# Expert stage of an attention-and-MoE kernel: token lists from a rank table, another order of the gathers, eight result slots, and fc2 products 512 and 256 wide

### What does this kernel compute?

```python
# x: (128, 64, 256) -> 8192 tokens of D = 256, E = 8 experts, DD = 1024 hidden, k_cap = 1024
# ... layer norm, qkv, attention of 64 tokens with 16 heads, output product, residual ...
tok = x.reshape(-1, d)
gate = jax.nn.softmax(tok @ Wgate.T, axis=-1)
k_cap = bs // E
vals, idx = jax.lax.top_k(gate.T, k_cap)          # each expert takes its 1024 best tokens
idx_flat = idx.T.reshape(-1)
w = vals.T
g = _ln(tok[idx_flat], mlp_g, mlp_b).reshape(k_cap, E, d)
y = jnp.einsum('ked,ehd->keh', g, fc1s) + b1s
y = jax.nn.gelu(y, approximate=True)
y = jnp.einsum('keh,edh->ked', y, fc2s) + b2s
y = y * w[..., None]
tok = tok.at[idx_flat].add(y.reshape(-1, d))
```

### What was edited?

- The lists: instead of a slot for every pair of token and expert, VectorE makes a table of running counts inside each tile of 128 tokens (one scan), and TensorE turns it into a table of differences. For an expert, 8 products of 2 columns and 8 of 128 columns look up, for each of its 1024 slots, the tile and the counts in it, and VectorE counts the lane with 8 operations that read PSUM. They stand after the second fc1 group of the expert before. GpSimd's `hits` and VectorE's `hot` operations are gone.
- GpSimd gathers the next expert's rows ahead of its splits of fc2 and fc1 weights.
- There are eight result slots instead of four. ScalarE writes bias times gate into a slot, and VectorE adds two PSUM halves to it, each times the gate.
- In fc2, `y_hi` meets both parts of the weights in one product of 512 columns; `y_lo` meets the high part in one of 256.
- ScalarE makes the high parts of the fc2 weights after fc1 groups 0 to 3, not 1, 3, 5 and 7. The loop over experts has a hint for its back edge. One wait at the end of stage A is for another semaphore. The constants grow from 3 to 6 blocks of 128 columns, and so does the table of ids.

```diff
-                    pe.wait_ge(sub_done, 2 * t + 4 if live(t + 1) else 2 * t + 2)
+                    if live(t + 1):
+                        pe.wait_ge(sub_done, 2 * t + 4)
+                    else:
+                        pe.wait_ge(olo_done, 2 * t)
...
-    SLOTS = 4
+    SLOTS = CH
...
+        f2_both = a("f2_both", [P, MB, 2, D], F32R)
...
+            with nc.Fori(1, E // 2 - 1, engines=(eng.engine,), hint_back_edge=True) as j:
...
             def gather(e, r):
                 pool.wait_ge(idx_done, e + 1)
                 need(pool, res_done, CH * (e - 1))
+                need(pool, grow_full, UNITS * KD * e)
                 waited((CH + 1) * e - CH)
                 for c in range(CH):
                     nc.gpsimd.indirect_dma_start(
                         rows[:, r, c, :], None, tokx, bass.IndirectOffsetOnAxis(ap=idx[:, r, c:c + 1], axis=0)
                     ).then_inc(got[c], 16)
 
-            def step(e, r, more):
+            def step(e, r, j, more):
+                if more:
+                    gather(e + 1, 1 - r)
                 split_f2(e)
                 if more:
-                    gather(e + 1, 1 - r)
                     split_f1(e + 1)
-                    if not (isinstance(e, int) and e + 2 >= E):
-                        hits(e + 2)
...
-            marks = ((over, over_n, ALU.is_gt), (level, level_n, ALU.is_equal))
-            for mark, _, op in marks:
-                nc.vector.tensor_scalar(mark, seg[:], cand[:, 0:1].bitcast(F32), None, op).then_inc(marks_done, 1)
-            for k, (mark, ranks, _) in enumerate(marks):
-                dve.wait_ge(marks_done, k + 1)
-                nc.vector.tensor_tensor_scan(ranks, mark, mark, 0.0, ALU.add, ALU.max).then_inc(scan_done, 1)
+            level_of = cand[:, 0:1].bitcast(F32)
+            nc.vector.tensor_scalar(level, seg[:], level_of, None, ALU.is_equal).then_inc(marks_done, 1)
+            dve.wait_ge(marks_done, 1)
+            nc.vector.tensor_tensor_scan(level_n, level, level, 0.0, ALU.add, ALU.max).then_inc(scan_done, 1)
+            nc.vector.tensor_scalar(over, seg[:], level_of, 0.0, ALU.is_gt, ALU.add, accum_out=before[:, 2:3])\
...
+            dve.wait_ge(fits_done, 1)
+            dve.wait_ge(marks_done, 2)
+            nc.vector.tensor_tensor(chosen, chosen, over, ALU.add).then_inc(chosen_done, 1)
+
+            dve.wait_ge(lane_full, 1)
+            nc.vector.tensor_copy(chosenT[:].rearrange("p q (h t g) -> p q h t g", h=2, g=SEG),
+                                  tr_bank[1][:].rearrange("p (g t q h) -> p q h t g", g=SEG, q=EP, h=2)).then_inc(lane_done, 1)
+            dve.wait_ge(tile_full, 1)
+            nc.vector.tensor_tensor_scan(rank, run_on, tr_bank[0][:], 0.0, ALU.mult, ALU.add).then_inc(rank_done, 1)
+            dve.wait_ge(rank_done, 1)
+            nc.vector.tensor_copy(tiles_n[:], rank.rearrange("p (q n) -> p q n", n=P)[:, :, P - 1]).then_inc(tiles_done, 1)
+            nc.vector.tensor_copy(rank_bf[:].rearrange("p q n -> p (q n)"), rank).then_inc(rank_done, 1)
+            dve.wait_ge(start_full, 1)
+            nc.vector.tensor_tensor(starts[:], sel_bank[:, 4:4 + EP].unsqueeze(2).broadcast_to((P, EP, 2)),
+                                    halves.unsqueeze(1).broadcast_to((P, EP, 2)), ALU.add).then_inc(starts_done, 1)
+            nc.vector.tensor_copy(look[:, :, P], sel_bank[:, 4 + EP:4 + 2 * EP]).then_inc(look_done, 1)
+            nc.vector.tensor_copy(look[:, :, P + 1], tile_up).then_inc(look_done, 1)
...
+            def begin(e, r, j):
+
+                need(dve, listed, 2 * (e - 1))
+                nc.vector.tensor_scalar(begun[:, r, :], slot_id, starts[:, j, r:r + 1] if isinstance(j, int) else
+                                        starts[:, bass.ds(j, 1), r:r + 1].rearrange("p q h -> p (q h)"), None,
+                                        ALU.is_ge).then_inc(begun_done, 1)
+
+            def tokens(e, r, half):
+
+                base = base_bank[:, 0:2 * CH].rearrange("p (c k) -> p c k", k=2)
+                dve.wait_ge(listed, 2 * e + half + 1)
+                if half == 0:
+                    need(dve, lane_found, CH * e)
+                    need(dve, idx_done, e)
+                    nc.vector.tensor_tensor(want[:], slot_no, base[:, :, 0], ALU.subtract).then_inc(want_done, 1)
+                    dve.wait_ge(want_done, e + 1)
+                for c in range(half * CU, (half + 1) * CU):
+                    nc.vector.tensor_scalar(lane_mark[:, c, :], row_bank[half][:, (c % CU) * P:(c % CU + 1) * P], want[:, c:c + 1],
+                                            0.0, ALU.is_lt, ALU.add, accum_out=lane_n[:, c:c + 1]).then_inc(lane_found, 1)
+                if half == 1:
+                    all_added(dve, e - 1)
+                    dve.wait_ge(lane_found, CH * (e + 1))
+                    nc.vector.tensor_tensor(idx[:, r, :], lane_n[:], base[:, :, 1], ALU.add).then_inc(idx_done, 1)
...
             def result(e, r, c):
 
                 s = c % SLOTS
+                weight = rows[:, r, c, bass.ds(e + D, 1)]
                 dve.wait_ge(fc2_full, CH * e + c + 1)
-                need(dve, added[s], 16 * (e * (CH // SLOTS) + c // SLOTS))
-                nc.vector.tensor_tensor(res[:, s, :], fc2_bank[c % 2][:, 0:D], b2_sb[:, bass.ds(e * D, D)],
-                                        ALU.add).then_inc(bias_done, 1)
                 dve.wait_ge(bias_done, CH * e + c + 1)
-                nc.vector.tensor_scalar_mul(res[:, s, :], res[:, s, :], rows[:, r, c, bass.ds(e + D, 1)])\
-                  .then_inc(res_done, 1)
-
-            def step(e, r, more):
+                nc.vector.scalar_tensor_tensor(res[:, s, :], fc2_bank[c % 2][:, D:2 * D], weight, res[:, s, :],
+                                               ALU.mult, ALU.add).then_inc(side_done, 1)
+                dve.wait_ge(side_done, CH * e + c + 1)
+                nc.vector.scalar_tensor_tensor(res[:, s, :], fc2_bank[c % 2][:, 0:D], weight, res[:, s, :],
+                                               ALU.mult, ALU.add).then_inc(res_done, 1)
...
+                    if more and n == LIST_AT + 1:
+                        tokens(e + 1, 1 - r, 0)
+                        tokens(e + 1, 1 - r, 1)
+                    if more and n == CH and not (isinstance(e, int) and e + 2 >= E):
+                        begin(e + 2, r, j + 1)
...
+                s = c % SLOTS
+                need(act, added[s], 16 * (e * (CH // SLOTS) + c // SLOTS))
+                nc.scalar.activation(res[:, s, :], b2_sb[:, bass.ds(e * D, D)], ACT.Copy,
+                                     scale=rows[:, r, c, bass.ds(e + D, 1)]).then_inc(bias_done, 1)
...
-                        split_f2(e, n // 2)
+                    if n < PIECES:
+                        split_f2(e, n)
...
+            for q in range(EP):
+                last = nc.tensor.transpose(tr_bank[0][:, q * P:(q + 1) * P], chosenT[:, q, :], ident)
+            last.then_inc(tile_full, 1)
...
+            nc.tensor.matmul(sel_bank[:], step_bf[:], rank_bf[:].rearrange("p q n -> p (q n)"), start=True, stop=True)\
+              .then_inc(look_full, 1)
+
+            def lists(e, r, j):
+
+                pe.wait_ge(begun_done, e + 1)
+                if isinstance(e, int) and e == 0:
+                    pe.wait_ge(look_done, 3)
+                need(pe, res_done, CH * (e - 1))
+                need(pe, idx_done, e)
+                rows_of = look[:, j, :] if isinstance(j, int) else look[:, bass.ds(j, 1), :].rearrange("p q n -> p (q n)")
+                for c in range(CH):
+                    nc.tensor.matmul(base_bank[:, 2 * c:2 * c + 2], begun[:, r, c * P:(c + 1) * P], rows_of[:, P:P + 2],
+                                     start=True, stop=True)
+                for c in range(CH):
+                    last = nc.tensor.matmul(row_bank[c // CU][:, (c % CU) * P:(c % CU + 1) * P],
+                                            begun[:, r, c * P:(c + 1) * P], rows_of[:, 0:P], start=True, stop=True)
+                    if c % CU == CU - 1:
+                        last.then_inc(listed, 1)
...
+            def fc2(e, c, more):
                 if c == 0:
...
+                    pe.wait_ge(idx_done, e + 2)
+                rows_c = slice(c * P, (c + 1) * P)
                 for m in range(MB):
-                    cut = slice(m * D, (m + 1) * D)
-                    for h, w in ((y_hi, f2_hi), (y_hi, f2_lo), (y_lo, f2_hi)):
-                        last = nc.tensor.matmul(fc2_bank[c % 2][:, 0:D], h[:, m, c * P:(c + 1) * P], w[:, cut],
-                                                start=i == 0, stop=i == 3 * MB - 1)
-                        i += 1
+                    both = f2_both[:, m, :, :].rearrange("p h d -> p (h d)")
+                    if m:
+                        nc.tensor.matmul(fc2_bank[c % 2][:, 0:D], y_lo[:, m, rows_c], f2_both[:, m, 0, :],
+                                         start=False, stop=False)
```

(194 more changed lines are left out.)

56 lines of the change are left out of this document (27 added, 29 removed).

### Where does the old version spend its time?

How to read it: one execution, slowest core, us unless ns; L and a number is a source line. 1 busy time by engine, 2 the same in 40 slices (tenths; PEclk the granted TensorE clock), 3 DMA queues, 4 the chain that set the end, 5 groups by cost and what they waited for, 6 DMA issues and landing times. The chain is left out here.

```text
span 1698.1 us, 49338 instructions
## 1 busy us (share of the span) xinstructions
PE 1584.7 (93%) x17136; PEld 1373.3 (81%) x17136; DVE 1348.9 (79%) x2854; ACT 1063.8 (63%) x2219; POOL 963.3 (57%) x1601
## 2 busy tenths in 40 slices
PE   4999999999999999999999999975549999999998
PEld 3788888888888888888888888865438888888897
DVE  7988988888988989898898888863967567676753
ACT  3777777777777767777777777762006553466453
POOL 5856565655556565655556565542136666766673
PEclk9999999999999999999999999996559999999999
DMA  4001010101101010101101010001202343433332
GB/s 145 20 14 37 27 39 28 39 27 31 35 27 40 27 40 26 40 27 33 33 27 40 27 39 24 21 30 52 79 26 82 70 86 65 95 84 67 55 76 25
DMA packets 56728, 76.75 MB, mean 45 GB/s; under 512 B 8160, under 2 KB 50400, under 8 KB 54496
## 3 DMA queue, kind: packets, MB, share of 16 engines
q1 hardware_dynamic: 44256, 56.92, 10.3%
q0 software_dynamic: 12288, 17.05, 6.3%
HBM read 48.51 MB, written 25.43 MB: 44 GB/s over the span
## 5 line engine op out<-in xcount | busy, mean ns | idle before, releaser
L337 POOL TENSOR_TENSOR prob<-prob,p_inv 128x512 f32<-128x512 f32 x128 | 135.2, 1057 | 395.4 <-DVE p_inv L495 395.4
L769 PE MATMUL bank<-w_hi,h_hi 128*128 128x512 f32 x768 | 330.9, 431 | 6.9 <-POOL w_lo L297 3.2
L769 PE MATMUL bank<-w_lo,h_hi 128*128 128x512 f32 x768 | 306.0, 398 | 0.0
L769 PE MATMUL bank<-w_hi,h_lo 128*128 128x512 f32 x768 | 305.3, 398 | 0.0
L349 POOL TENSOR_TENSOR raw<-raw,rstd 128x512 f32<-128x512 f32 x256 | 262.3, 1056 | 5.0
L666 ACT COPY pT<-bank 64x256 f32<-64x256 f32 x512 | 187.6, 367 | 48.4 <-PE bank L822 42.2
L647 ACT ACTIVATE sq<-raw 128x512 f32<-128x512 f32 x256 | 160.8, 628 | 42.9 <-DVE ss L466 26.1
L458 DVE COPY raw<-bank 128x512 f32<-128x512 f32 x256 | 175.1, 686 | 11.9 <-PE bank L769 9.6
L769 PEld LDWEIGHTS bank<-w_hi,h_hi 128*128 128x128 f32 x768 | 146.0, 190 | 39.3 <-POOL w_lo L297 3.6
L769 PEld LDWEIGHTS bank<-w_hi,h_lo 128*128 128x128 f32 x768 | 145.7, 190 | 34.8
L466 DVE TENSOR_REDUCE ss<-sq 128x8 f32<-128x512 f32 x256 | 166.5, 671 | 0.3 <-ACT sq L647 0.3
(11 more groups left out here) (150 smaller groups left out, 4329.1 us busy)
## 6 DMA issues: line engine op xcount, KB each, us to landing
tokx<-row SPq DMA_DIRECT2D x64, 132.0 KB, 1.8
xs<-in_x SPq DMA_DIRECT2D x64, 128.0 KB, 2.1
xr<-in_x SPq DMA_DIRECT2D x64, 128.0 KB, 2.2
out_x<-tok SPq DMA_DIRECT2D x64, 128.0 KB, 2.0
f_raw<-in_fc1T SPq DMA_DIRECT2D x8, 1024.0 KB
f_raw<-in_fc2T SPq DMA_DIRECT2D x8, 1024.0 KB, 4.9
raw<-in_wqkvT SPq DMA_DIRECT2D x4, 512.0 KB, 5.3
v_sb<-in_wqkvT SPq DMA_DIRECT2D x2, 512.0 KB, 7.3
```

The costliest lines, as they stand in the source:

```text
L337: nc.gpsimd.tensor_tensor(part, part, p_inv[:, half, :].unsqueeze(2).broadcast_to((P, HB, SEQ)), ALU.mult).then_inc(prob_done, 1)
L769: last = nc.tensor.matmul(qkv_bank[b % 3][:], hh[:, r, k, :], ww[:, k, cut], start=n == 0, stop=n == 3 * KD - 1)
```

### What were the times without the change?

| what | before |
|---|---|
| median of 3 runs | 1697.81 us (1697.37 to 1700.48) |
| the profiled execution's own time, its span | 1700.06 us, 1698.1 us |
| busy: PE, PEld, DVE, ACT, POOL | 1584.7, 1373.3, 1348.9, 1063.8, 963.3 us |
| fc1 product L1390, 128x512, x768 | 394 to 417 ns each |
| fc2 product L1405, 128x256, x1536 | 283 to 291 ns each |
| ACT gelu L1304 x128, high part L1309 x128 | 689 ns, 621 ns each |
| DVE result, bias L1227 x64, weight L1230 x64 | 423 ns, 1074 ns each |
| POOL gather L1074 x64, adding store L1089 x64 | 1018 ns, 1614 ns each |

### What happened to the run time?

Change in run time: -0.92%.

The changed kernel took 1683.72 us (median of 4 runs, 1679.32 to 1685.63) against 1698.55 us for the kernel before (1697.37 to 1700.48): ratio 0.9908, 95% interval 0.9886 to 0.993. It is faster, by 15 us or 0.9%, where 39 us were forecast, and outside the range of 1646 to 1674 us. The profiled execution took 1679.32 us, its span is 1677.5 us, against 1698.1 us before.

A forecast was written before the change was run, and what follows sets the result against it. The prediction took TensorE to bound the expert stage, busy 51.60 of 51.60 us in expert 1. Its terms, 21 (lists) + 5 (fc2) + 13 (loop experts) + 2 (expert 0) - 2, made 39 us, so 1659 us, range 1646 to 1674.

The forecast's parts named there:

- the strongest way to a slower kernel: GpSimd, expert stage: eight gathers at 1.25 us and a 5.03 us split stand ahead of fc2; slower given chance 0.02.
- row numbers held up by the previous expert's stores: GpSimd's gathers: if row numbers come late, waiting for those stores, PE waits for fc2 low parts in seven experts.
- 12 us each: Late row numbers: PE waits 12 us in each of seven experts, and the time would be about 1743 us.
- The lists and the wide fc2: Expert stage: cheaper lists save 3 us, seven times, 21; fc2's wide products save 0.08 us a chunk, 5 in all.
- The fc2 form alone: fc2: eight products each of 512 and 256 columns take 2.79 us a chunk, not 2.87; 5 us in all.
- The loop experts: Results reading PSUM in both operations, without GpSimd's hits: 3 to 4 us back in each of four experts, 13 in all.
- The first list: Building it: second transposes and one table product more in series, but no one-hot operands; 1 us more.
- expert 0, 2 us less beside the lists: Expert 0: some 2 us back from the new result form and the absence of GpSimd's hits.
- The last expert: Expert 7: no list gain, as that counts seven times; only fc2's 0.08 us a chunk.
- the four early high parts: ScalarE, first four fc1 groups: 689 + 621 ns a group nearly PE's 1.38 us; list gain cut from 3.6 to 3 us.
- Stage A: Larger constants and the wait in stage A: 1 us at most, either way.

### Why was the prediction wrong?

**The step that failed is the order on GpSimd**, where the eight gathers of the next expert's rows now stand ahead of the split that makes the low parts of this expert's fc2 weights. The forecast named it as the strongest way to a slower kernel and gave it no term in the sum of 39 us. It had the two durations that make the cost, eight gathers at 1.25 us and a split of 5.03 us, and did not set them against the length of the new fc1 stage. That length it could have had: 16 groups of 1.38 us and 1.3 us of list products are 23.3 us, and 23.1 were measured. In the changed kernel GpSimd starts on the row numbers 9.9 us into an expert, the gathers end at 21.1 and the split at 26.1 us; fc2 waits 3 us (in expert 0 1.2 us). The forecast's condition for this, row numbers held up by the previous expert's stores, was not needed: VectorE wrote them right behind the last of its eight counts of lanes. That the wait follows their time was shown by two more kernels: with VectorE writing them 1.8 us sooner the stop was 1.3 us and the kernel took 1665.3 us, and with the gathers moved ahead in the kernel before, whose numbers come after 20 us, it was 9.2 us and the kernel took 1763.2 us. The measured price: with nothing but the gathers put back behind the split the kernel took 1655.4 us and not 1683.7, ratios 0.9745 and 0.9908 to the same kernel before, 1.6% or 28 us. This is the main cause of the measured outcome: the change saves 43 us of the 1698, and gives 28 of them back through the gathers' new place. Experts 1 to 6 show it alone: 323.0 us before, 308.4 after, 283.9 with the gathers behind.

**What the gathers' new place was worth: nothing.** With the gathers put back behind the split they end 21.1 us into the expert, and ahead of it also after 21.1 us: the four splits fit into the time before the row numbers are there. Their rows are first used 31.7 us into the expert.

**A part of the price is clock.** Of the 4.7 us that expert 1 lost against the kernel with the gathers behind (51.9 to 47.3), 3.0 stand ahead of fc2 and 1.6 in it, by half clock for its first microseconds. Experts 1, 2, 4 and 6 lost so, 3 and 5 little more than the stop (50.6 us). The forecast's "12 us each" for the bad case was too much as a size and put no clock beside it.

**The lists and the wide fc2, 3.7 us an expert forecast.** With the gathers behind, expert 1 fell from 51.6 to 47.3 us, 4.3 us: the fc1 part from 26.8 to 23.1, fc2 from 24.8 to 24.1. The fc1 part of the last expert before, which has no list products, took 22.7 us, so the sixteen new products and ScalarE's earlier high parts of the weights together cost only some 0.4 us. The fc2 form alone, put back, made expert 1 0.64 us longer, 5.1 us in eight, where 5 were forecast.

**The loop experts, 13 us forecast.** Experts 2 to 5 had been 4.2, 4.1, 2.6 and 2.7 us longer than expert 1, 13.7 in all, and are all 47.3 or 47.4 us with the gathers behind, as expert 1. Before, VectorE's multiply of a result had lasted 7.79 us beside GpSimd. The result no longer waits: it took 0.48 us at 1343.53 us in the midst of 5.04 us of GpSimd's splits. Whether the new form of the result (both operations read PSUM) or GpSimd's two list operations, which are gone, did it was not taken apart; that the new form runs at its normal length beside GpSimd speaks for the form.

**The first list, 1 us more forecast, and expert 0, 2 us less beside the lists.** It was 3 us shorter from the search to the first fc1 product (82.7 to 79.7). The one-hot operands and their 64 products at half clock (4.80 us of the chain of waits before) seem to have weighed more than the second set of transpositions; this was not taken apart. Expert 0 fell from 57.0 to 51.4 us with the gathers behind, 5.6 us, where 3.7 + 2 were forecast.

**The last expert, about 0.6 us less forecast, is 4.3 to 4.9 us longer**, with the end of the kernel, in all four kernels that have the change's expert stage (52.5 us before, 56.8 after and with the gathers behind); 2.9 us of that lie in its fc1 part. ScalarE's first gelu there starts 3.95 us after the expert's first product, before the change 1.64 us after it, with nothing in the profile that it waits for, and PE stands for 1.8 us ahead of the third group. In the changed kernel PE then runs at half clock for some microseconds. With the gathers behind it stands for 2.0 us and keeps the full clock, and is as late in the end: the next groups start 1.76 us apart and not 1.38, at the pace of ScalarE, which makes a gelu, a high part of y and a high part of the fc2 weights for each. So the four early high parts, which the forecast feared, cost something here, where ScalarE starts late. What delays its first gelu was not tried and stays open.

**Stage A** began the search at 1179.2 to 1183.2 us in four kernels whose stage A is the same, so what the change did there can't be read from single profiles.

Without the stop the forecast of 1659 us would have been 4 us from the 1655.4 us measured, in part because misses cancelled: experts 1 to 6 gave 39 us where the sizes for lists, fc2 and loop made 35, and two terms (the first list, the last expert) missed by 4 and 5 us in opposite directions. What took it out of its range was one order of two blocks of work on an engine that is busy 57% of the time.

### What carries over to other kernels?

When a block is moved forward on an engine off the critical path, write down the time at which its input comes, and add the durations up to the first consumer of what now stands behind it; an idle engine (GpSimd at 57%) can still hold up the busy one if it idles ahead of the wrong block. Work whose inputs are there early belongs into the time in which the engine waits for the late input. Saving time on the bottleneck shortens the slack of everybody who had to be done by then: fc1's end came 3.7 us sooner, and the stop was 3 us.

### What did the runs show of the hardware?

A stop of TensorE of 2.9 us ahead of fc2 was followed by a granted clock of 0.66 over the next 5 us in expert 1, so by some 3.5 us at 1.2 GHz, and likewise in three other experts (stops of 2.55 to 2.96 us); in two it stayed at 1.00 behind a stop of the same length (2.96 us). Behind stops of 1.3 us it did not fall in experts 1 to 6 of the kernel in which VectorE wrote the row numbers sooner; they took 48.8 or 48.9 us each. In the last expert the clock fell behind a stop of 1.8 us in the changed kernel, and not behind one of 2.0 us with the gathers put back. So a stop of 3 us cost between once and one and a half times its length.

Two kinds of VectorE operation did not run beside GpSimd's tensor operations: the low part of y, with two inputs in SBUF, lasted 6.05 us beside four splits in a row, and the old multiply by the gate, from SBUF to SBUF, 7.79 us beside four splits and two list operations. These two were not let in between operations that followed each other directly, though both records begin 0.5 us ahead of the first split's. Right behind the first, in the same expert, they took turns (timelines of DVE and POOL, expert 1 of the changed kernel):

```profile
1338.85 0.68 DVE L1224 TENSOR_TENSOR y_lo<-y,y_hi 128x512 fp32r<-128x512 f32 x1
1339.12 1.56 POOL L1060 TENSOR_TENSOR f_lo<-f_raw,f_hi 128x512 fp32r<-128x512 f32 x1 [0.74 <-ACT f_hi L1277]
1339.46 1.77 DVE L1224 TENSOR_TENSOR y_lo<-y,y_hi 128x512 fp32r<-128x512 f32 x1
1340.64 1.73 POOL L1060 TENSOR_TENSOR f_lo<-f_raw,f_hi 128x512 fp32r<-128x512 f32 x1
```

Here the splits lasted up to 1.74 us each and not 1.3, and the low parts up to 1.77 us and not 0.69. Why the row of four ran through before and not here stays open. Where the splits stood 0.47 us apart, and beside gathers, the low parts took 0.69 us. Results that read PSUM and one tensor of SBUF took 0.48 us beside four splits in a row. The Trainium skill, page "SBUF — State Buffer", section "SBUF: two separate sides", says that VectorE and GpSimd share one pair of ports that is locked for a whole instruction, that a VectorE operation in a two-port mode needs it, or one with two SBUF inputs beside a GpSimd operation that reads SBUF, and that the other side blocks fully. The numbers just given agree with that. The page also says that whichever starts first gets the pair. The low part that began at 1338.85 us, ahead of a split, agrees; the one of 6.05 us does not, as it began at 1332.88 us by the records, GpSimd's first split at 1333.39, and it was VectorE that waited while the four splits took 4.98 us, their usual time (5.03 and 5.04 us elsewhere).
